# Layer 0's rows normalised and stored tile by tile within the layer's steps, and layer 1's map mixed at layer 0's beginning

### What is the reference?

```python
def _layernorm(x, axis=-1, eps=1e-05):
    m = jnp.mean(x, axis=axis, keepdims=True)
    v = jnp.var(x, axis=axis, keepdims=True)
    return (x - m) / jnp.sqrt(v + eps)
...
    # L0: edge MLP weights w, per-edge products, segment sum, W2/W3 maps
    return cos * sc + sin * conv
...
    # L1: products with W1..W5, segment sum, then
    hs = m_agg[:, :MUL0] @ Ws * LIN_S
...
    return x + jax.nn.relu(h)
...
x = _layernorm(x + _L0_gnn_ref(x, ...), axis=-1)
x = _layernorm(x + _L1_gnn_ref(x, ...), axis=-1)
```

### What was edited?

`close_layer_0` is gone. In layer 0, VectorE computes each tile's inverse root with 3 Newton steps (`scale_row`) at the end of step h = 3, and ScalarE applies it (`norm_row`) at the beginning of `take_results` and stores the tile's rows at its end (`store_row`). A row buffer runs one tile behind (`all_rows` has an extra tile ahead, stored to an extra place of the table). The last tile is done after the loops. Layer 1's map is mixed by TensorE and VectorE ahead of layer 0's first chunk. Only the core of the removed function is shown.

```diff
--- before.py
+++ after.py
...
@@ -388,8 +392,16 @@
             product = sb("product", [P, 2, CH, PROD])
             radial = sb("radial", [2 * RAD, 2, SPAN])
             angles = sb("angles", [P, 14])
+            end_s = sb("end_s", [MUL0, MUL0])
+            end_v = sb("end_v", [MUL1, MUL1])
+            map1_scale = sb("map1_scale", [P, BLOCKS, 4])
+            row_scale = sb("row_scale", [P, 5])
+            row_use = sb("row_use", [P, 2])
             away = sb("away", [P, D])
             hidden = sb("hidden", [2 * HID, SPAN])
+            mid_s = spread[0:MUL0, 1, 0:BLOCKS, :].rearrange("p k f -> p (k f)")
+            mid_v = product[0:MUL1, 1, 0:3 * ROW // PROD, :].rearrange("p k f -> p (k f)").rearrange(
+                "p (c r) -> p c r", c=3)
             hid_bank = psum("hid_bank", [2 * HID, 512])
             w_banks = psum("w_banks", [P, 4, 512])
             chosen = w_banks[:, 2, 512 - CH * WIN:].rearrange("p (k n) -> p k n", n=WIN)
...
@@ -554,6 +573,10 @@
 
             sp.dma_start(slab[:], total[0:P, :]).then_inc(slab_stored, 16)
             begun = node_counter(sp, "sp_begun")
+            if weighted:
+                for place, name in ((mid_s, "mid_s"), (mid_v, "mid_v"), (end_s[:], "end_s"), (end_v[:], "end_v"),
+                                    (map1_scale[:], "map1_scale")):
+                    sp.dma_start(place, io[name]).then_inc(mids_in, 16)
 
             def load_node(tile):
                 sp.sem_inc(totals_complete, 1)
@@ -719,6 +742,17 @@
                                    start=(b == 0), stop=(b == NT - 1))
                 mm.then_inc(match_used, 1)
 
+            def mix_maps():
+                pe.wait_ge(mids_in, 16 * 5)
+                for k in range(BLOCKS):
+                    cols = slice(k * P, (k + 1) * P)
+                    pe.matmul(turn_bank[:, k * MUL0:(k + 1) * MUL0], mid_s[:, cols], end_s[:], start=True, stop=True)
+                    for c in range(3):
+                        at = (k * 3 + c) * MUL1
+                        mm = pe.matmul(map_bank[:, at:at + MUL1], mid_v[:, c, cols], end_v[:], start=True, stop=True)
+                mm.then_inc(mixed, 1)
+                pe.wait_ge(mix_taken, 1)
+
             begun, done = node_counter(pe, "pe_begun"), node_counter(pe, "pe_done")
             pe.sem_inc(transposed, 1)
             if not weighted:
@@ -729,6 +763,7 @@
                 pe.wait_ge(slots_made, 1)
                 make_weights(0)
                 make_hidden(1, 0, 1)
+                mix_maps()
 
             def step(c, i, h):
                 if weighted and not is_last(c, 1):
@@ -767,7 +802,21 @@
                 nc.scalar.activation(angles[:, 11:12], keep["row_sum"][:, place], ACT.Copy, scale=-1 / D)
                 act.drain()
                 nc.scalar.activation(away[:], row, ACT.Square, bias=angles[:, 11:12],
-                                     accum_out=keep["row_square"][:, place])
+                                     accum_out=keep["row_square"][:, place]).then_inc(row_summed, 1)
+
+            def norm_row(tile):
+                row = keep["all_rows"][:, bass.ds(tile, 1), :].rearrange("p t f -> p (t f)")
+                act.wait_ge(scale_ready, tile + 1)
+                nc.scalar.copy(row_use[:], row_scale[:, 3:5])
+                act.drain()
+                nc.scalar.activation(row, row, ACT.Identity, bias=row_use[:, 1:2],
+                                     scale=row_use[:, 0:1]).then_inc(row_normed, 1)
+
+            def store_row(tile):
+                act.wait_ge(row_normed, tile + 2)
+                act.dma_start(keep["x1_table"].rearrange("(t p) f -> p t f", p=P)[
+                    :, bass.ds((tile + NT) % (NT + 1), 1), :],
+                    keep["all_rows"][:, bass.ds(tile, 1), :]).then_inc(x1_stored, 16)
 
             def turn_angle(place):
                 small = nc.scalar.activation
@@ -804,17 +853,21 @@
             def take_results(tile):
                 act.wait_ge(mapped, tile + 1)
                 if weighted:
+                    norm_row(tile)
                     place = bass.ds(tile, 1)
                     sine_attr, cosine = turn_angle(place)
                     row, own = (keep[name][:, place, :].rearrange("p t f -> p (t f)") for name in ("rows", "sc"))
                     nc.scalar.activation(row, results[:, 1:], ACT.Copy, scale=sine_attr)
                     nc.scalar.activation(own, own, ACT.Copy, scale=cosine).then_inc(results_out, 1)
+                    store_row(tile)
                 else:
                     act.wait_ge(relus_used, tile + 1)
                     nc.scalar.activation(relus[:], results, ACT.Relu).then_inc(results_out, 1)
 
             begun, done = node_counter(act, "act_begun"), node_counter(act, "act_done")
             act.sem_inc(results_out, 1)
+            if weighted:
+                act.sem_inc(row_normed, 1)
             if not weighted:
                 closed = node_counter(act, "act_closed")
 
@@ -907,6 +960,9 @@
             over_rest(act, begun, turn_out, take_results)
             act.wait_ge(transposed, NT + 2)
             take_rows(slice(NT, NT + 1))
+            norm_row(NT)
+            store_row(NT)
+            act.wait_ge(x1_stored, 16 * (NT + 1))
             act.wait_ge(next_zeros, 16 * (LOOPS - 1))
 
         @block.vector
@@ -914,6 +970,16 @@
             passes = dve.alloc_register(f"dve_passes{layer}")
             dve.reg_mov(passes, 0)
             nc.vector.tensor_copy(slots, keep["window_nodes"][:]).then_inc(slots_made, 1)
+
+            def take_mix():
+                dve.wait_ge(mixed, 1)
+                nc.vector.tensor_tensor(
+                    keep["map1"][:, :, 0:MUL0], turn_bank[:, 0:BLOCKS * MUL0].rearrange("p (k f) -> p k f", k=BLOCKS),
+                    map1_scale[:, :, 0:1].broadcast_to([P, BLOCKS, MUL0]), ALU.mult)
+                nc.vector.tensor_tensor(
+                    keep["map1"][:, :, MUL0:].rearrange("p k (c u) -> p k c u", c=3),
+                    map_bank[:, 0:BLOCKS * 3 * MUL1].rearrange("p (k c u) -> p k c u", k=BLOCKS, c=3),
+                    map1_scale[:, :, 1:].unsqueeze(3).broadcast_to([P, BLOCKS, 3, MUL1]), ALU.mult).then_inc(mix_taken, 1)
 
             def weigh(c, i, h):
 
@@ -1002,6 +1068,7 @@
                 dve.wait_ge(keep["y_in"], 32)
             dve.sem_inc(window_added, 1)
             if weighted:
+                take_mix()
                 weigh(0, 0, 0)
             first_spread(0, 0)
 
@@ -1023,6 +1090,27 @@
                 nc.vector.scalar_tensor_tensor(norm[:, 3:4], moments[:, 0:1], -1.0, norm[:, 2:3], ALU.mult, ALU.mult)
                 dve.drain()
                 nc.vector.tensor_scalar(row, row, norm[:, 2:3], norm[:, 3:4], ALU.mult, ALU.add).then_inc(normed, 1)
+
+            def scale_row(tile):
+                summed, squared = (keep[name][:, bass.ds(tile, 1)] for name in ("row_sum", "row_square"))
+                var, root, rest, scale, shift = (row_scale[:, k:k + 1] for k in range(5))
+                dve.wait_ge(row_summed, tile + 1)
+                dve.wait_ge(row_normed, tile + 1)
+                nc.vector.tensor_scalar(var, squared, 1 / D, EPS, ALU.mult, ALU.add)
+                dve.drain()
+                nc.vector.tensor_scalar(root.bitcast(I32), var.bitcast(I32), 1, None, ALU.logical_shift_right)
+                dve.drain()
+                nc.vector.tensor_scalar(root.bitcast(I32), root.bitcast(I32), -1.0, float(ROOT_BITS), ALU.mult, ALU.add)
+                for k in range(ROOT_STEPS):
+                    dve.drain()
+                    nc.vector.tensor_tensor(rest, root, root, ALU.mult)
+                    dve.drain()
+                    nc.vector.scalar_tensor_tensor(rest, rest, -0.5, var, ALU.mult, ALU.mult)
+                    dve.drain()
+                    better = root if k < ROOT_STEPS - 1 else scale
+                    nc.vector.scalar_tensor_tensor(better, rest, 1.5, root, ALU.add, ALU.mult)
+                dve.drain()
+                nc.vector.scalar_tensor_tensor(shift, summed, -1 / D, scale, ALU.mult, ALU.mult).then_inc(scale_ready, 1)
 
             def step(c, i, h):
                 if not is_last(c, 1):
@@ -1030,8 +1118,8 @@
                         weigh(c + 1, i, h + 1)
                     first_spread(c + 1, h + 1)
                 sum_windows(c, h)
-                if not weighted and h == 3:
-                    if_ready(dve, i, begun, normalise_node)
+                if h == 3:
+                    if_ready(dve, i, begun, scale_row if weighted else normalise_node)
                 if not weighted and not is_last(c, RING):
                     match_piece(c + 1, i + (h + 1) // RING, (h + 1) % RING)
 
@@ -1062,109 +1150,16 @@
                                             float(P), lane[:, k:k + 1], ALU.mult, ALU.add)
                 dve.drain()
 
+            begun = node_counter(dve, "dve_begun")
             if not weighted:
-                begun = node_counter(dve, "dve_begun")
```

(40 more changed lines are left out.)

### Where does the old version spend its time?

The page is one execution under the profiler, slowest core; times in us unless marked ns, Lnnn a source line. Parts: engine busy times, 40 slices in busy tenths (PEclk is TensorE's granted clock), DMA queues, the critical chain, the costliest instruction groups (busy, mean ns, idle before and its releaser), DMA issues. The chain is left out here.

```text
span 3917.1 us, 74755 instructions
## 1 busy us (share of the span) xinstructions
PE 3599.7 (92%) x17882; PEld 2345.2 (60%) x17883; DVE 2535.5 (65%) x4750; ACT 609.0 (16%) x1826; POOL 2865.7 (73%) x3029
## 2 busy tenths in 40 slices
PE   6999999999999998989977999999999999999997
PEld 4556565555555565555655666666666666666665
DVE  4666666666666666666647776766666767667665
ACT  2122122121221221221223000000000000000000
POOL 3777777777777777777746777777777777777775
PEclk8899999999988999998987999999999999999998
DMA  8555443433444343433424333333333333333333
GB/s 274 143 145 142 131 108 104 108 103 103 108 108 105 101 108 105 108 104 102 109 74 112 100 98 94 98 95 97 98 94 98 95 97 98 94 98 98 94 98 82
DMA packets 335518, 424.26 MB, mean 108 GB/s; under 512 B 68896, under 2 KB 255088, under 8 KB 335216
## 3 DMA queue, kind: packets, MB, share of 16 engines
q0 software_dynamic: 145376, 249.86, 26.6%
q1 hardware_dynamic: 169696, 139.72, 11.7%
q10 hardware_dynamic: 20400, 34.23, 2.6%
HBM read 338.58 MB, written 84.95 MB: 108 GB/s over the span
## 5 line engine op out<-in xcount | busy, mean ns | idle before, releaser
L543 POOL DMA_INDIRECT gathered<-src_table,edge_src x1563 | 1482.1, 948 | 505.7 <-issue 475.9
L543 POOL DMA_INDIRECT gathered<-x_table,edge_src x1451 | 1376.6, 949 | 499.4 <-issue 442.1
L657 PE MATMUL window<-product,spread 128*128 128x320 f32 x3150 | 1034.0, 486 | 6.0 <-DVE spread L948 6.0
L657 PEld LDWEIGHTS window<-product,spread 128*128 128x128 f32 x3150 | 652.7, 213 | 466.9 <-issue 275.9
L926 DVE TENSOR_TENSOR product<-w_banks,gathered 128x256 f32<-128x256 f32 (+1 forms) x896 | 341.7, 381 | 613.7 <-DMA gathered<-src_table,edge_src 606.6
L717 PE MATMUL fetch_bank_even<-row_parts,match 128*128 128x480 bf16 x2695 | 563.8, 366 | 0.3
L717 PE MATMUL fetch_bank_odd<-row_parts,match 128*128 128x480 bf16 x2695 | 563.7, 366 | 0.0
L639 PE MATMUL w_banks<-fc,hidden 64*128 64x192 f32 x3136 | 402.4, 354 | 160.5 <-DVE spread L948 155.2
L657 PE MATMUL window<-gathered,spread 128*128 128x160 f32 x2924 | 449.6, 305 | 78.7 <-DMA gathered<-x_table,edge_src 44.2
L657 PEld LDWEIGHTS window<-gathered,spread 128*128 128x128 f32 x2924 | 416.8, 192 | 141.8 <-issue 116.7
L931 DVE TENSOR_TENSOR product<-w_banks,gathered 128x192 f32<-128x192 f32 x1568 | 487.0, 345 | 0.0
(11 more groups left out here) (141 smaller groups left out, 2013.9 us busy)
## 6 DMA issues: line engine op xcount, KB each, us to landing
slab<-total SPq DMA_DIRECT2D x452, 80.0 KB
total<-slab SPq DMA_DIRECT2D x450, 80.0 KB
sums<-total SPq DMA_DIRECT2D x98, 320.0 KB
gathered<-src_table,edge_src POOLq DMA_INDIRECT x1563
gathered<-x_table,edge_src POOLq DMA_INDIRECT x1451
total<-zeros ACTq DMA_DIRECT2D x55, 320.0 KB
total<-zeros SPq DMA_DIRECT2D x45, 320.0 KB
radial<-in_radial ACTq DMA_DIRECT2D x224, 32.0 KB
```

The source lines that it names most:

```text
L543: pool.indirect_dma_start(place, None, table, bass.IndirectOffsetOnAxis(keep["src"][0:rows, t:t + 1], axis=0),).then_inc(rows_in[h], 16)
L657: mm = pe.matmul(window[:, 0:width], spread[:, h % 2, k, :], row, start=(k == 0), stop=row is rows[-1][1])
```

### How fast was the old version?

| what | before |
|---|---|
| median of 3 runs | 3917.56 us |
| the profiled execution's own time, its span | 3918.95 us, 3917.1 us |
| TensorE, VectorE, ScalarE, GpSimd busy | 3599.7, 2535.5, 609.0, 2865.7 us |
| layer 0's gathers on GpSimd (L543) | 1563, 948 ns each, 505.7 us idle before them, of it 475.9 "issue" |
| VectorE's idle time before its products (L926) | 613.7 us, of it 606.6 behind a gather |
| chain of waits, shares of the span | GpSimd's gathers 35%, issue 11%, all else 0% |
| stretch 1000 to 1500 us | TensorE busy 461.44 us, VectorE 310.42, ScalarE 104.62, granted clock 0.91 |
| stretch 3000 to 3500 us (layer 1) | TensorE busy 482.21 us, granted clock 1.00 |

### Faster or slower?

The kernel now needs 10.3% more time.

| what | before | after |
|---|---|---|
| median | 3917.39 us (4 runs) | 4322.69 us (4 runs, 4320.48 to 4324.85) |
| ratio, 95% interval | | 1.1033 [1.1014, 1.1052] |
| span of the profiled execution, mean granted clock | 3917.1 us, 0.942 | 4318.7 us, 0.890 |
| TensorE's waits for `hidden` (ScalarE's activation) | none in its longest waits | 552.5 us in 48 waits, 47 of them 11.4 to 11.9 us |
| VectorE's waits for gathers of layer 0 | 606.6 us | not among its longest waits |

The change costs 405 us, 10.3%. First the page of the changed kernel: busy time of each engine and its share of the span, two groups (busy, mean ns | idle before and its releaser).

The account below looks back on a forecast made before the run. GpSimd's gathers bound layer 0 before, TensorE after the change. The sum was 3918 - 12 (block) + 385 (stalled iterations) - 25 (iterations without a tile) = 4266 us; predicted 4265 us, between 4160 and 4370.

Parts of the forecast that it names:

- Layer 0 goes at the gathers' pace: Layer 0 before the change: GpSimd's gathers set the pace, 7 per chunk at 1.25 us, 35 us per iteration.
- A cycle between three engines: Layer 0: ScalarE's take_results waits for VectorE's scale, holding back TensorE's activation; TensorE stalls 11 to 12 us per tile iteration.
- Such an iteration grows by 7 to 9 us: Layer 0 iterations with a tile: growth left after TensorE's slack; 48 of them give 340 to 430 us.
- the 2.7 that TensorE's idle share had given: TensorE's slack in a layer 0 iteration at the gathers' pace: 8% of 35 us, 2.7 us.
- up to 5 us at the full clock: TensorE's slack in a layer 0 iteration, upper figure if its clock is full: up to 5 us.
- Iterations without a tile return about 25 us: Layer 0 iterations that have no tile: they give back about 25 us of the growth.
- The block between the layers saves 12 us: Between layers 0 and 1: removing the block saves 12 us; about 8 us stays for the last tile.
- The strongest rival: Layer 0: gathers run ahead, the iteration catches up the whole stall, 3906 us; faster by over 0.2% had chance 0.06.

### Why was the prediction right, and where its terms were off?

The main cause of the 405 us: in each of 47 iterations TensorE stands still for 11.7 us (552 us in all), because ScalarE, before it makes the activation that TensorE needs, waits in `take_results` for a scale that VectorE computes only after TensorE's own last window. With the same work done, and ScalarE's norm and store only put behind a later activation, the kernel took 3913.5 us against 3911.7 of the kernel before (ratio 1.0006 [0.9996, 1.0015]). This shows that the order makes the loss of 405 us, and not the work.

- *Layer 0 goes at the gathers' pace, 35 us in an iteration of four steps.* Right: the marks of successive tiles lie mostly 33 to 37 us apart before, 35 on average, and in the changed kernel, where TensorE is the limit, GpSimd's idle time before them grew by 388 us.
- *A cycle between three engines stalls TensorE for 11 to 12 us in each iteration with a tile.* Right: 47 waits with a mean of 11.7 us (the forecast had 48 of them). The parts too: 13 small operations took 3.04 us (forecast 3.1), the branch ahead of them 0.96 (0.9), and from the angle's start to the activation's start it was 5.25 us with the store's issue (forecast 5.1).
- *Such an iteration grows by 7 to 9 us.* Too low: 35.0 became 44.6 on average, 9.6 more, which makes some 450 us in place of 385. In one iteration of 44.47 us the slack at the gathers' pace is 35.0 - 28.9 = 6.1 us, and 3.8 of it went to the clock: the matmuls behind the stall ran slowly, and the step took 10.29 us in place of 6.51. In the stretch 1094.97 to 1099.97 us the granted clock was 0.50, 1.2 GHz, and it had been 1.00 before the stall (1070 to 1083 us). What is left of the slack, 2.3 us, is close to the 2.7 that TensorE's idle share had given. So that 2.7 came near by way of the clock; the other figure of the forecast, up to 5 us at the full clock, left out what the clock takes.

```profile
1070.00:1083.00 13.00, 13.00 (x58) 8.49 (x56) 9.80 (x28) 1.27 (x4) 9.96 (x11) 1.00 0.35 88
...
1094.97:1099.97 5.00, 5.00 (x17) 3.06 (x17) 3.13 (x11) 0.05 (x1) 0.00 (x0) 0.50 0.02 7
1105.26:1137.70 32.44, 32.40 (x150) 20.67 (x150) 26.53 (x75) 2.98 (x5) 23.70 (x26) 1.00 0.43 114
```

  (Busy time by stretch: us, then TensorE, weight loads, VectorE, ScalarE, GpSimd, then granted clock, DMA share, GB/s.) The Trainium skill's page "TensorE: Matmul & The Clock Gate" (Part 1, What's actually happening) has the array's clock at 1.2 GHz when it has been idle and 2.4 GHz when busy; by that page, the trace agrees: 0.50 behind the stall, 1.00 later on.
- *Iterations without a tile return about 25 us.* Undersized: two iterations of which one has no tile took 70.7 us, so the latter about 26.3 us, against 35; they return 8.7 us each, some 52 us in six such pairs. This miss and the one before it have opposite signs, and together they put the sum 38 us low.
- *The block between the layers saves 12 us.* It was 13.4. But the prediction left out the beginning: the mixing waits for its inputs and then runs ahead of the first products, which begin at 89.6 us in place of 70.0. The first tile's results came 22.9 us later, of which 11.8 us is the cycle's first stall; with the stall taken away by the order it came 10.6 us later than before. The mixing alone, put first in the kernel before, cost 5.6 us (ratio 1.0015 [1.0006, 1.0024]).
- *The strongest rival, the ring of gathers lets the iteration catch up with the stall.* It didn't, as TensorE had 28.9 us of work left in an iteration, and 28.9 + 11.8 already exceeds 35.

The forecast of 4265 us lay 58 us low of 4322.7, inside its range. The mechanism was right. The sum was low by its terms for the clock and the beginning, and part of that was offset by luck, as the iterations without a tile returned twice what they were put at.

That the stall is the cause also shows in doses. With VectorE's scale made one step earlier the stall fell to 3.8 us and the kernel to 3974.3 us. With 1, 3 and 5 Newton steps the waits were 485.4, 552.5 and 618.3 us, even steps of 66 to 67 us, and the times 4292.5, 4322.7 and 4422.3 us, uneven ones of 30 and 100. The uneven part lies mostly in the low clock behind the stall: the step there took 4.9, 4.0 and 4.6 us longer than at the full clock, on average over 46 iterations.

Even without the stall the change brings nothing (3913.5 us against 3911.7), though the block between the layers is as short there. Two losses stand against its 13.4 us. One is the later beginning: with the mixing alone moved there, the fifth chunk's last gather was issued 6.4 us later, and the kernel took 5.6 us more. The other arises near the layer's end and isn't the beginning's. A chunk there sums a second window of nodes, and behind it the next chunk's first product comes 9 to 11 us after that chunk's last gather in all three kernels (the one before, the one with the mixing alone moved, and the one without the stall). Before, and with the mixing alone moved, the products were back at 2.7 us five chunks later; in the one without the stall they stayed 8 to 13 us behind to the end, where the layer's last product came some 10 us later after the last gather than before. What kept them there is open: VectorE's 13 operations and branch, 4 us more in an iteration, are a candidate, and no run took them apart.

### What carries over to other kernels?

Before work is put into another engine's idle time, follow where the result is waited for: an in-order engine that waits for it also holds back all that stands behind, here the activation that the busiest engine needs. Ask whether the producer can deliver before the consumer gets there, in the same step; if it can't, put the wait later, behind what others need. A stall of the busiest engine is to be priced with the slower steps behind it, and against the slack of that iteration; one without the stall gives back no more than its own slack.

### What did the runs show of the hardware?

The clock's share was larger than the idle share had told. A stall of 3.8 us (VectorE's scale made one step earlier) was followed by a step 4.5 us longer than at the full clock, 4.6 on average; stalls of 10.3 to 13.2 us cost about as much, 3.7 to 5.3 us. So a short stall can cost more in clock than in waiting. The granted clock of that kernel before its stall and behind it, by stretch as above:

```profile
1040.00:1048.80 8.80, 8.80 (x44) 5.97 (x42) 6.06 (x27) 2.38 (x9) 6.67 (x8) 1.00 0.32 84
...
1052.61:1058.61 6.00, 6.00 (x18) 3.74 (x19) 3.97 (x13) 0.60 (x1) 4.48 (x6) 0.50 0.55 148
```

In layer 1, which the change doesn't touch, ScalarE's busy time grew from 41.7 to 116.0 us in 500 us. The removed block held one table load, ahead of its first square root, and the two kernels that have the block load nothing in layer 1. All five without it load tables again and again within the loop; likely the one load had left the right table in place, but no run put back that load alone (groups of the stretch 3400 to 3900 us of the changed kernel):

```profile
L897 ACT ACT_TABLE_LOAD x31 | 39.8, 1283 | 30.3 <-DVE rows L1092 21.8 <-PE name_bank_even L729 5.1 <-PE name_bank_odd L729 3.1
L791 ACT ACT_TABLE_LOAD x14 | 18.0, 1283 | 0.8 <-issue 0.6
L876 ACT ACT_TABLE_LOAD x13 | 16.7, 1283 | 0.2
```

Over the layer these are 207 loads and 265.6 us, and layer 1 took 1842.7 us against 1847.0: they filled idle time. (With only the mixing moved, and no such loads, layer 1 was 3.4 us shorter as well, 1843.6 us, so that difference isn't theirs.) The Trainium skill's page "ScalarE: Activation LUTs" (What ACT_TABLE_LOAD costs) gives 1283 ns for a load, and the trace agrees. It adds about 1380 ns of drain to each switch; here a load began 0.02 us after the copy before it ended (3411.46 to 3411.48 us) and the next copy 0.02 us after the load, so a switch took 1.3 us, and the measurement decides:

```profile
3411.19 0.27 ACT L792 COPY turned<-map_bank 128x128 f32<-128x128 f32 x1
3411.48 1.28 ACT L897 ACT_TABLE_LOAD   x1
3412.78 0.30 ACT L897 COPY name_columns<-fetched_names 128x128 f32 x1
```
